# Routed rows gated by slot and scattered to a row per token and choice, plain loads in attention, another order of the units

**Profiler page.** The page is one execution under the profiler, slowest core; times in us unless marked ns, Lnnn a source line. Parts: engine busy times, 40 slices in busy tenths (PEclk is TensorE's granted clock), DMA queues, the critical chain, the costliest instruction groups (busy, mean ns, idle before and its releaser), DMA issues. The chain is left out here.

```text
span 814.1 us, 25178 instructions
## 1 busy us (share of the span) xinstructions
PE 689.5 (85%) x9536; PEld 565.6 (69%) x9536; DVE 619.1 (76%) x1263; ACT 444.5 (55%) x946; POOL 440.6 (54%) x535
## 2 busy tenths in 40 slices
PE   3678998999999999999999999867677776767764
PEld 2466888999898899999999999734444544445442
DVE  6989997887668877777777777446887768887687
ACT  6766766655666666666666666613333434334331
POOL 2434997760444544444444444056667776677763
PEclk9999999999999999999999999989999999999996
DMA  9833320000223222222222225121222232222322
GB/s 245 238 88 119 108 77 20 29 27 28 60 66 75 85 66 66 63 68 63 67 60 67 67 64 63 57 54 30 72 67 73 69 114 74 66 73 71 112 62 60
DMA packets 79061, 61.73 MB, mean 76 GB/s; under 512 B 10498, under 2 KB 70276, under 8 KB 78948
## 3 DMA queue, kind: packets, MB, share of 16 engines
q1 hardware_dynamic: 70308, 42.41, 17.4%
q0 software_dynamic: 8640, 17.71, 9.6%
HBM read 38.20 MB, written 21.89 MB: 74 GB/s over the span
## 5 line engine op out<-in xcount | busy, mean ns | idle before, releaser
L483 POOL DMA_INDIRECT srows<-normed_rows,source x142 | 137.6, 969 | 188.6 <-PE banks L1235 141.4
L604 ACT CAST hidden<-hidden 128x512 f16<-128x512 f32 x206 | 127.3, 618 | 159.1 <-DVE hidden L955 158.1
L961 DVE TENSOR_TENSOR hidden<-hidden 128x512 f16<-128x512 f32 x194 | 133.7, 689 | 77.2 <-ACT hidden L604 57.5
L955 DVE TENSOR_TENSOR hidden<-hidden,banks 128x512 f32<-128x512 f32 x206 | 140.5, 682 | 26.9 <-ACT hidden L599 17.9
L1277 PE MATMUL banks<-sxh,wwords 128*128 128x256 f16 x568 | 154.9, 273 | 2.1 <-issue 1.9
L1279 PE MATMUL banks<-sxh,wwords 128*128 128x256 f16 x568 | 154.8, 273 | 0.0
L1278 PE MATMUL banks<-sxl,wwords 128*128 128x256 f16 x568 | 154.8, 273 | 0.0
L1294 PE MATMUL banks<-wwords,hidden 128*128 (+1 forms) x824 | 145.2, 220 | 6.9 <-DVE hidden L961 3.5
L1295 PE MATMUL banks<-wwords,hidden 128*128 (+1 forms) x824 | 144.7, 220 | 0.3 <-issue 0.3
L1296 PE MATMUL banks<-wwords,hidden 128*128 (+1 forms) x824 | 144.7, 220 | 0.0
L599 ACT ACTIVATE hidden<-banks 128x512 f32<-128x512 f32 x206 | 122.3, 594 | 6.0 <-PE banks L1279 5.7
(11 more groups left out here) (183 smaller groups left out, 1510.2 us busy)
## 6 DMA issues: line engine op xcount, KB each, us to landing
sorted_results<-ybuf SPq DMA_DIRECT2D x71, 128.0 KB
rows<-x SPq DMA_DIRECT2D x32, 256.0 KB, 5.4
normed_rows<-rows SPq DMA_DIRECT2D x16, 256.0 KB, 4.0
r_rows<-rows SPq DMA_DIRECT2D x32, 128.0 KB
stage<-r_rows SPq DMA_DIRECT2D x16, 256.0 KB
out<-rows SPq DMA_DIRECT2D x16, 256.0 KB
srows<-normed_rows,source POOLq DMA_INDIRECT x142
stage<-w1e SPq DMA_DIRECT2D x8, 256.0 KB, 2.9
```

Of the source, the lines that this page charges most:

```text
L483: G.indirect_dma_start(srows[:, r % NXB, t, :], None, rows_in, bass.IndirectOffsetOnAxis(source[:, r * TPU + t:r * TPU + t + 1], 0)).then_ ...
L604: A.copy(guh[:, v % 2, h * 2 * UNIT:(h + 1) * 2 * UNIT], gu[:, i % 2, :]).then_inc(sem["gu_hi"], 1)
L955: V.tensor_tensor(gu[:, i % 2, :], sg[:, i % 2, :], psum[2 * (i % 2) + 1][:, :], ALU.mult).then_inc(sem["gated"], 1)
L961: V.tensor_tensor(gul[:, v % 2, s], gu[:, i % 2, :], guh[:, v % 2, s], ALU.subtract).then_inc(sem["gu_lo"], 1)
```

**Starting point.**

| | us |
|---|---|
| median of 3 runs | 815.39 (813.11 to 816.37) |
| profiled execution, own time | 815.87 |
| its span | 814.1 |
| PE busy | 689.5 (85%) |
| PEld busy | 565.6 (69%) |
| DVE busy | 619.1 (76%) |
| ACT busy | 444.5 (55%) |
| POOL busy | 440.6 (54%) |
| gathers of routed rows, POOL, 142 | 137.6 busy, 969 ns each |
| fetches in attention, POOL, 64 and 64 | 60.4 and 62.1 busy, 944 and 971 ns each |

**Reference program.**

```python
xn = layernorm(x)
# recurrent attention, 16 heads of 8 channels, xx = previous token - token
r, k, v = ((xn + xx * maa) @ W.T + b  for r, k, v)
A = einsum(r, k) * Wmat                      # within a chunk
y = einsum(A, v) + einsum(r, state) * wb     # and from the state before it
state = ws * state + einsum(k * wk, v)
s = y @ Wo.T + bo
# experts: 8 routed (width 512, two per token), 8 shared (width 64 each)
probs = softmax(xn @ gate_W.T); gates = top 2 of probs
routed = sum over e of gates[e] * ((silu(xn @ w1e) * (xn @ w3e)) @ w2e)
shared = mean over n of (silu(xn @ w1s) * (xn @ w3s)) @ w2s
out = x + s * silu(0.5 * shared + 0.5 * routed)
```

**Change tried.**

- The gate probabilities (times 0.5 and the scale) of all eight experts are stored behind each token's row in DRAM (128 + 8 numbers), and come along with the gather. VectorE multiplies them with the unit's expert mask and sums them: one gate per slot.
- ScalarE applies that gate when it evicts the down product, 128 columns at a time.
- The sorting numbers carry a sign for the second choice, from which a destination row per slot is worked out. Two indirect DMAs of GpSimd per unit, five units behind the gathers, scatter the rows to one row per token and choice; empty slots go to rows of their own. The plain store is gone.
- In attention two plain DMAs of the sync queue load the two choices of a unit. GpSimd adds them and the shared part. The two gating steps on ScalarE and VectorE are gone, and the residual addition moves from VectorE to GpSimd.
- The token-major k comes from four f32 transposes of the channel-major k in place of matmuls; the matmuls then make v alone, 128 columns instead of 256.
- All engines take the steps of the attention units in a new order.

```diff
+    RW = P + EXPERTS
+    rows_in = nc.dram_tensor("normed_rows", (NTOK, RW), F32, kind="Internal").ap()
     r_rows = nc.dram_tensor("r_rows", (NA, P, 512), F32, kind="Internal").ap()
-    rows_out = nc.dram_tensor("sorted_results", (ROUTED * UNIT, P), F32, kind="Internal").ap()
+    rows_out = nc.dram_tensor("expert_rows", (2 * NTOK + ROUTED * UNIT, P), F32, kind="Internal").ap()
...
-            def sp_down(v):
-                r = v - SHARED
-                if r >= 0:
-                    nc.sync.wait_ge(sem["y_out"], v + 1)
-                    nc.sync.dma_start(rows_out[r * UNIT:(r + 1) * UNIT, :].rearrange("(t p) d -> p t d", p=P),
-                                           ybuf[:, r % NYB, :, :]).then_inc(sem[f"y_stored{r % NYB}"], 16)
+            def sp_probs():
+                nc.sync.wait_ge(sem["gates"], 1)
+                nc.sync.dma_start(rows_in[:, P:RW].rearrange("(t p) e -> p t e", p=P), probs[:, :, :]).then_inc(sem["probs_out"], 16)
...
+                    for i in range(NYB):
+                        nc.sync.wait_ge(sem[f"y_stored{i}"], 16 * TPU * len(range(i, ROUTED, NYB)))
+                if u >= 2:
+                    nc.sync.wait_ge(sem["moe_silu"], u - 1)
+                for k in range(2):
+                    nc.sync.dma_start(picked[k][:, u % 2, :, :], moe_unit[k][g, tt]).then_inc(sem[f"picked{u % 2}"], 16)
...
+            def pool_scatter(r):
+                G.wait_ge(sem["y_out"], SHARED + r + 1)
+                if r == 0:
+                    G.wait_ge(sem["dest"], 1)
+                for t in range(TPU):
+                    G.indirect_dma_start(rows_out, bass.IndirectOffsetOnAxis(dest[:, r * TPU + t:r * TPU + t + 1], 0),
+                                         ybuf[:, r % NYB, t, :], None).then_inc(sem[f"y_stored{r % NYB}"], 16)
...
-            def pool_fetch(u, b):
...
+            def pool_add(u, step):
                 p0 = picked[0][:, u % 2, :, :]
-                G.tensor_tensor(p0, p0, of_unit(u, ffn), ALU.add).then_inc(sem["first_added"], 1)
+                if step == 0:
+                    G.wait_ge(sem[f"picked{u % 2}"], 32 * (u // 2 + 1))
+                    G.tensor_tensor(p0, p0, picked[1][:, u % 2, :, :], ALU.add).then_inc(sem["pair_added"], 1)
+                else:
+                    G.wait_ge(sem["pair_added"], u + 1)
+                    if u == 0:
+                        G.wait_ge(sem["y_out"], SHARED)
+                    G.tensor_tensor(p0, p0, of_unit(u, ffn), ALU.add).then_inc(sem["moe"], 1)
+
+            def pool_end(u):
+                s = u % 2
+                G.wait_ge(sem["s_read"], u + 1)
+                G.wait_ge(sem[f"x_again{s}"], 16 * (u // 2 + 1))
+                G.tensor_tensor(res[:, s, :], res[:, s, :], xin[:, s, :, :].rearrange("p b d -> p (b d)"),
+                                ALU.add).then_inc(sem["res"], 1)
...
-            for r in range(ROUTED):
-                pool_sorted(r)
+            for r in range(ROUTED + SCATTER_LAG):
+                if r < ROUTED:
+                    pool_sorted(r)
+                if r >= SCATTER_LAG:
+                    pool_scatter(r - SCATTER_LAG)
             pool_state0()
             for u in range(-2, NA + 3):
-                if at(u + 1):
-                    pool_mask(2 * (u + 1))
+                if at(u - 2):
+                    pool_end(u - 2)
+                if at(u - 1):
+                    pool_low(2 * (u - 1))
+                if at(u):
+                    pool_mask(2 * u)
+                    pool_mask(2 * u + 1)
                 if at(u - 1):
                     pool_low(2 * (u - 1) + 1)
-                if at(u + 1):
-                    pool_fetch(u + 1, 3)
-                    pool_fetch(u + 1, 0)
                 if at(u):
-                    pool_add(u)
-                if at(u + 1):
-                    pool_fetch(u + 1, 2)
-                    pool_mask(2 * (u + 1) + 1)
-                    pool_fetch(u + 1, 1)
-                if at(u):
-                    pool_low(2 * u)
+                    pool_add(u, 0)
+                    pool_add(u, 1)
...
+                    A.wait_ge(sem["slot_gate"], r + 1)
+                    if r == 0:
+                        A.wait_ge(sem["dest"], 1)
                     if r >= NYB:
-                        A.wait_ge(sem[f"y_stored{r % NYB}"], 16 * (r // NYB))
-                    A.mul(ybuf[:, r % NYB, :, :].rearrange("p t d -> p (t d)"), src, 1.0 / SW / SW).then_inc(sem["y_out"], 1)
+                        A.wait_ge(sem[f"y_stored{r % NYB}"], 16 * TPU * (r // NYB))
+                    for t in range(TPU):
+                        i = A.mul(ybuf[:, r % NYB, t, :], src[:, t * P:(t + 1) * P], slot_gate[:, r % GRING, t:t + 1])
+                    i.then_inc(sem["y_out"], 1)
...
-            def act_gated(u):
...
-                    act_mask(u, 0)
-                    act_mask(u, 1)
-                if at(u - 2):
-                    act_high(2 * (u - 2) + 1)
-                if at(u):
                     act_mask(u, 2)
                     act_mask(u, 3)
                     act_k(u)
+                    act_mask(u, 0)
+                    act_mask(u, 1)
+                if at(u - 1):
+                    act_moe(u - 1)
+                if at(u):
                     act_v(u, 0)
-                if at(u - 2):
-                    act_moe(u - 2)
                 if at(u - 1):
-                    act_gated(u - 1)
+                    act_high(2 * (u - 1))
                 if at(u):
                     act_v(u, 1)
                 if at(u - 1):
-                    act_high(2 * (u - 1))
+                    act_high(2 * (u - 1) + 1)
...
+            def dve_dest():
...
+            def dve_slot_gate(v, step):
+                r = v - SHARED
+                if step == 0:
+                    if r == 0:
+                        V.wait_ge(sem["unit_experts"], 2)
+                    V.tensor_tensor(picked_gate[:, r % 2, :, :], srows[:, r % NXB, :, P:RW], rep_mid(eun[:, r, :], TPU),
+                                    ALU.mult).then_inc(sem["gate_picked"], 1)
+                else:
+                    V.wait_ge(sem["gate_picked"], r + 1)
+                    if r >= GRING:
+                        V.wait_ge(sem["y_out"], SHARED + r - GRING + 1)
+                    V.tensor_reduce(slot_gate[:, r % GRING, :], picked_gate[:, r % 2, :, :], AX, ALU.add).then_inc(sem["slot_gate"], 1)
...
-            def dve_moe(u):
...
-            def dve_end(u):
...
-                if at(u - 2):
-                    dve_end(u - 2)
+                if at(u):
+                    dve_inter(u)
+                    dve_select(2 * u)
                 if at(u + 1):
                     dve_kdec(u + 1, 0)
-                    dve_decay(2 * (u + 1), 1)
                 if at(u - 1):
                     dve_gate(u - 1)
                 if at(u + 1):
                     dve_decay(2 * (u + 1), 0)
                     dve_kdec(u + 1, 1)
+                    dve_decay(2 * (u + 1), 1)
+                    dve_state(2 * (u + 1))
+                    dve_state(2 * (u + 1) + 1)
                 if at(u):
                     dve_select(2 * u + 1)
                 if at(u + 1):
-                    dve_state(2 * (u + 1))
-                    dve_state(2 * (u + 1) + 1)
-                if at(u):
-                    dve_moe(u)
-                if at(u + 1):
                     dve_decay(2 * (u + 1) + 1, 0)
                     dve_decay(2 * (u + 1) + 1, 1)
-                    dve_inter(u + 1)
-                    dve_select(2 * (u + 1))
...
+                T.wait_ge(sem["k32"], u + 1)
                 for s in range(2):
                     b = 2 * i + s
-                    o = psum[0][:, s * 256:(s + 1) * 256]
-                    T.matmul(o, f2[:, :], brw[:, 0:256], start=True, stop=False)
+                    T.transpose(psum[0][:, 2 * s * P:(2 * s + 1) * P], k32[:, u % 2, b * P:(b + 1) * P], C("ident"))
+                    o = psum[0][:, (2 * s + 1) * P:(2 * s + 2) * P]
+                    T.matmul(o, f2[:, :], brw[:, P:2 * P], start=True, stop=False)
                     n = 0
                     for shift in range(2):
                         ch, cl = cols(xh, g, shift)(tt)[:, b, :], cols(xl, g, shift)(tt)[:, b, :]
                         for a, m in ((ch, wph), (ch, wpl), (cl, wph)):
-                            j = T.matmul(o, a, m[:, 3 * shift + 1:3 * shift + 3, :].rearrange("p a d -> p (a d)"),
-                                         start=False, stop=(n == 5))
+                            j = T.matmul(o, a, m[:, 3 * shift + 2, :], start=False, stop=(n == 5))
                             n += 1
...
-                    pe_local(2 * u)
+                    pe_k(u)
+                if at(u - 1):
+                    pe_inter(u - 1)
+                    pe_av(2 * (u - 1))
                 if at(u - 2):
                     pe_out(u - 2)
                 if at(u):
+                    pe_kv(u, 0)
+                    pe_local(2 * u)
```

(124 more changed lines are left out.)

2 lines of the change are left out of this document (removed).

**After the run.** The edit cost 8.3% of the run time.

The change made the kernel slower: 881.26 us (880.57 to 885.44, 9 runs) against 814.49 us (813.11 to 816.37, 10 runs), a ratio of 1.083 (95% interval 1.081 to 1.085). The profiled execution spans 879.4 us against 814.1.

What follows compares the result with a forecast made beforehand. It took GpSimd to become the routed stage's limit in place of TensorE, and VectorE to set attention's pace: 815 + 45 - 61 = 799 us, with a range of 758 to 828 us.

Steps and rivals of the forecast that it cites:

- The routed stage, forecast at 45 us lost: Routed expert stage: over 71 units, two added scatters each make GpSimd the limit instead of TensorE, costing 45 us.
- GpSimd needs 4 x 1.24 = 4.96 us per unit, more than 4.17: it becomes the limit: Routed stage: if a scatter costs what a gather does, four indirect DMAs on GpSimd exceed TensorE's 4.17 us per unit.
- The two small VectorE operations per unit and the second ScalarE eviction fit below that.: Routed stage: the added gating work on VectorE and ScalarE fits below GpSimd's 4.96 us per unit.
- The attention stage, forecast at 61 us gained: Attention, 16 units at VectorE's pace: less VectorE work and half the idle time removed gain 16 x 3.8 = 61 us.
- the forecast 13.2: Attention: a unit was to take about 13.2 us after the change, from about 17 us before.
- The wait of 3.4 us before the decay multiply: Attention: VectorE idle time, put at 3.5 us per unit; the new order was counted on to remove about half.
- The way to the other side: Whole kernel: wait stays, attention gains only 35 us, scatters cost 50 us, ending at 830 us; slower by over 0.5%: 0.23.
- a releaser without a name: Attention: what ends the idle time before the decay multiply was not named, so only about half its removal was counted.

**Why the prediction was wrong.**

It said 799 us and faster; the kernel took 881 us. The main cause: the two indirect scatters per routed unit slow TensorE itself, and do not only fill GpSimd. With the scatters replaced by a plain store the changed kernel took 752 us, so they cost 129 us.

- **The routed stage, forecast at 45 us lost; it lost 150.** The step that failed is "GpSimd needs 4 x 1.24 = 4.96 us per unit, more than 4.17: it becomes the limit". It priced the scatters by the time that GpSimd spends on them (0.79 us more per unit, which over the some 50 units left is nearer 40 us than 45). That price is real but small: two additions on GpSimd in the place of the scatters, with GpSimd then busy 88%, gave 5.00 us per unit and 791 us in all, 39 us more than with neither. A single gather more than the two per unit, read by nobody and with GpSimd busy only 51%, gave 5.73 us per unit and cost 85 us. Two plain DMAs per unit on the same engine cost 2 us. So indirect DMAs have a second price. While GpSimd prepares several in a row, the semaphores that TensorE's matmuls raise change late: from 300 to 500 us, 59 of 121 came more than 0.8 us after the recorded end of the matmul, and none of 192 before the change. Evictions and scatters wait for them, and a unit took 6.51 us. Why an indirect DMA does this to TensorE, no run here shows.
- **"The two small VectorE operations per unit and the second ScalarE eviction fit below that."** With the plain store in place of the scatters, a routed unit took 4.47 us instead of 4.18 and the stage ended 23 us later than before the change: the gating by slot isn't free, and TensorE is busy for 99 of 100 us there again. Which part of the gating costs this was not taken apart.
- **The attention stage, forecast at 61 us gained; it gained 85.** The direction was right, and the term was sized too small: 11.6 us per unit instead of the forecast 13.2. The wait of 3.4 us before the decay multiply, half of which the prediction expected the new order to remove, went altogether, and mostly for another reason: with plain loads in place of the eight fetches, and the old order and all else kept, the idle time before that multiply fell from 37.1 to 7.2 us in 180 us. So this wait, too, is mostly the price of indirect DMAs. The timeline of the kernel before has it inside a row of four fetches:

```profile
649.60 0.94 POOL L519 DMA_INDIRECT rows<-sorted_results,pos  x1 [0.31 <-issue]
649.67 0.68 DVE L1087 TENSOR_TENSOR rows<-rows 128x512 f32<-128x512 f32 x1
...
649.79 0.64 PE L1403 MATMUL banks<-wwords 32*64 32x256 f32 x16
...
650.27 0.41 DVE L1017 TENSOR_TENSOR wwords<-banks,wk 128x256 f32<-128x256 f32 x1
...
650.85 0.95 POOL L519 DMA_INDIRECT hidden<-sorted_results,pos  x1 [0.30 <-issue]
...
652.10 0.94 POOL L519 DMA_INDIRECT rows<-sorted_results,pos  x1 [0.30 <-issue]
...
654.08 1.23 DVE L1039 TENSOR_TENSOR wwords<-banks,wmat 128x1024 f32<-128x1024 f32 x1 [3.40 <-remote]
```

  VectorE sits idle from 650.68 to 654.08 us, and goes on 1.0 us after the last fetch of the row (652.10 + 0.94). The local products that it waits for (line 1403) are recorded as ended at 650.43, but the semaphore that they raise changes at 654.06 us in the trace. All 14 waits of this kind from 569 to 790 us ended 0.95 to 1.06 us after the last of a row of four fetches. The kernel with the plain loads alone gained only 27.5 us, since the gating operations then ran beside GpSimd's and took 0.70 us each instead of 0.39, about 20 us over the 16 units. The rest of the 85 us is of the change's other parts together: the gating gone from attention, the residual moved, k by transposes, the new order. They were not run one by one.
- **The way to the other side** was named (the scatters and their waits cost 50 us, 830 us in all), with too small a price for the same reason. The warning stood in the line of the decay multiply: its wait is put down to "remote", a semaphore that changed while no recorded instruction had just ended, and the prediction took it as a releaser without a name. VectorE waited there for TensorE while TensorE's work stood as done, during rows of indirect DMAs.

The change thus takes eight indirect DMAs out of each of 16 attention units, 128 in all, and puts 142 into the routed stage, where TensorE is the limit: the stage that can least bear them.

**What to carry to other kernels.**

Count the indirect DMAs on GpSimd against the time of TensorE as well as of GpSimd. In this kernel two per 4.2 us left TensorE busy for the whole of 100 us; a third cost 1.3 us per unit and a fourth 1.7 us more (with the granted clock then at 0.83 instead of 1.00), although GpSimd had time to spare. Whether spacing them out helps was not run. To price such a thing before building on it, add one that nobody reads, and beside it a control that occupies the same engine in another way; the difference told in two runs what the busy shares did not. A wait whose releaser the profile can't name is worth asking what the other engines do during it: in the attention stage before the change it ended each time about 1 us after a row of indirect DMAs.

**What the runs showed of the hardware that was not expected.**

- Several indirect DMAs in a row on GpSimd hold TensorE's completions up until shortly after the last one. In the changed kernel, from 300 to 500 us, the last late raise came 0.5 to 1.4 us after the end of each of the 22 rows of four to eight; with four gathers per unit it was up to 1.9 us. Plain DMAs of the same size from the same queue (0.60 us of GpSimd each, against 0.94 to 1.07) and additions on GpSimd did not slow the kernel so. In the run with three gathers per unit, late raises followed all 17 rows of three that began 0.9 us after the row before, and none of the 15 that began 3.3 us or more after it: it seems to add up over rows. That is read from one trace and not tested.
- The raises of ScalarE and VectorE were not held: in the changed kernel all of them stood within 0.02 us of their instruction's end, where 59 of TensorE's 121 were more than 0.8 us late and the latest 5.2 us.
- The Trainium skill, "SBUF — State Buffer", section "SBUF: two separate sides", has TensorE never wait for another engine there. The runs don't contradict it, as they don't show where TensorE is held; they show that a third gather per unit on GpSimd, which nobody reads, cost 85 us.
- Two gathers and two scatters per unit (6.51 us) cost less than four gathers (7.45 us); in the latter TensorE's granted clock was 0.83 of full speed from 300 to 400 us, against 0.97. How much of the difference is the clock's stays open.
